# Two of sixteen gathered row blocks per loop are read by one-hot products instead of an indirect DMA

### What does this kernel compute?

```python
feat0 = fe                       # [3125, 8 heads, 16]
f = feat0
for _ in range(5):               # the hops 0 to 4
    msg = f[src] * a[:, :, None] # one row of 128 fp32 per edge, times its attention weight
    agg = segment_sum(msg, dst, num_segments=n)
    f = 0.85 * agg + 0.15 * feat0
...
deg = segment_sum(w_a, dst_a, num_segments=n)     # GCN: weighted adjacency
norm = dinv[src_a] * w_a * dinv[dst_a]
h = segment_sum((x @ W)[src_a] * norm[:, None], dst_a) + b      # three layers
```

### What does the change do?

In hops 1 to 4 the last two items of each loop's sixteen are no longer gathered by GpSimd. In the score stage VectorE compares the items' source keys with all 25 x 125 node keys and makes a one-hot block of 25 x 128 bf16 values per partition for each of the two items (`make_picks`); it is stored to HBM and, in each hop, loaded again by a queue of ScalarE, one loop ahead. At the start of a hop the fp32 table is split into three bf16 tables whose sum is the fp32 value (`split_table`). TensorE then makes the rows of an item as the sum of 25 buckets x 3 parts = 75 bf16 products in the first 128 columns of PSUM bank 7 (`gather_rows`), and VectorE multiplies them by the weights straight from PSUM (`weigh_gathered`). Bank 7 is shared with the matmuls of the adjacency build, which move from the even groups of a loop to the odd ones. GpSimd gathers 14 items per loop in all 51 loops, where before it left the pad items out. The second load of `x` moves from before hop 1 to after hop 4, since its buffer holds a part of the split table.

```diff
-MASKS = 9
+MASKS = 10
+
+ON_PE = 2
+PE_CHUNK = CHUNKS - ON_PE
+SPLIT = 3
+KEY_BASE = 0x3000
+REP = 4
...
+        picks_d = dram("picks_d", (ITERS, ON_PE, P, NB * P), BF16)
...
+        picks = sb("picks", [P, ON_PE, NB, P], BF16)
+        src_row = sb("src_row", [P, ON_PE, P], BF16)
+        node_key = sb("node_key", [P, NB, REP], BF16)
+        node_key_i = picks[:, 1].rearrange("p b e -> p (b e)")[:, 0:2 * NB * REP].bitcast(I32)
+        src_key = picks[:, 0].rearrange("p b e -> p (b e)")[:, 0:KB * P].rearrange("p (k e) -> p k e", e=P)
+        split_high = sb("split_high", [P, NB - 16, SPLIT, F], BF16)
...
+            def load_src_row(r, t):
+                sp.dma_start(src_row[:, t, :], item_src_d[bass.ds(r, 1), t, :].rearrange(
+                    "o e -> (o e)").partition_broadcast(P)).then_inc(src_row_in[t], 16)
...
+                        if k % 2:
+                            t = k // 2
+
+                            sp.wait_ge(picks_made[t], r + 1)
+                            sp.dma_start(picks_d[bass.ds(r, 1), t].rearrange("o p n -> (o p) n"),
+                                         picks[:, t].rearrange("p b e -> p (b e)")).then_inc(picks_out[t], 16)
+                            load_src_row(r + 1, t)
...
-                        for j in range(G - (k == SLOTS - 1 and r0 >= FULL_ITERS)):
+                        if table is tab_he:
+                            here = G - (k == SLOTS - 1 and r0 >= FULL_ITERS)
+                        else:
+                            here = G - (k == SLOTS - 1) * ON_PE
+                        for j in range(here):
                             landed = got if table is tab_he else (got_first, got_second, got, got)[j]
...
                         stage_group(r, k)
+                        if k % 2 == 0:
+                            t = k // 2
+                            act.dma_start(picks[:, t].rearrange("p b e -> p (b e)"),
+                                          picks_d[bass.ds(r, 1), t].rearrange("o p n -> (o p) n")
+                                          ).then_inc(picks_in[t], 16)
...
+            def split_table(n):
+
+                for k in range(BANKS):
+                    b0, b1 = bank_buckets(k)
+                    act.wait_ge(sums_out, n * BANKS + k + 1)
+                    nc.scalar.copy(split_of(b0, b1)[0:BN, :, 0, :], na[0:BN, b0:b1]).then_inc(high_ready, 1)
+                for k in range(BANKS):
+                    b0, b1 = bank_buckets(k)
+                    act.wait_ge(rest_ready, n * BANKS + k + 1)
+                    nc.scalar.copy(split_of(b0, b1)[0:BN, :, 1, :], rest_of(k)).then_inc(mid_ready, 1)
...
+            def gather_rows(s, r, t, building):
+
+                if building:
+                    pe.wait_ge(acc_ready, r * BSLOTS + (steps_before(s) + t + 1))
+                else:
+                    pe.wait_ge(rows_used, r * ON_PE + (picked_before(s) * ON_PE + t))
+                pe.wait_ge(picks_in[t], r * 16 + 16 * (picked_before(s) + 1))
+                for b in range(NB):
+                    for n in range(SPLIT):
+                        mm = nc.tensor.matmul(bank(7, F), picks[0:BN, t, b, :],
+                                              split_of(b, b + 1)[0:BN, 0, n, :],
+                                              start=(b == 0 and n == 0), stop=(b == NB - 1 and n == SPLIT - 1))
+                mm.then_inc(rows_gathered, 1)
+
             def sum_groups(s, r0, r1, building):
+                if s and r0 == 0:
+                    pe.wait_ge(split_ready, s * BANKS)
+                if s and not building:
+                    pe.wait_ge(acc_ready, steps_before(s + 1) + 1)
                 with pe.Fori(r0, r1) as r:
                     for k in range(SLOTS):
-                        if building and k % 2 == 0:
+                        if s and k % 2 == 0:
+                            gather_rows(s, r, k // 2, building)
+                        if building and k % 2:
                             u = k // 2
                             pe.wait_ge(prod_ready, r * BSLOTS + (steps_before(s) + u + 1))
 
-                            pe.wait_ge(acc_ready, r * BSLOTS + (steps_before(s) + u + 1))
+                            pe.wait_ge(rows_used, r * ON_PE + (picked_before(s) * ON_PE + u + 1))
                             for j in range(BG):
                                 mm = nc.tensor.matmul(ps[:, 7 * BANK + j * CELL:7 * BANK + (j + 1) * CELL],
                                                       hot_p[:, u, j, :], prod[:, u, j, :], start=True, stop=True)
...
-            def weigh(r, k):
-
-                rows_ = ga[:, k].rearrange("p g (h d) -> p (g h) d", h=HEADS)
-                by = ex_it[:, bass.ds(item_of(r, k), G), :].rearrange("p g h -> p (g h)").unsqueeze(2).to_broadcast(
-                    [P, G * HEADS, HD])
-                v.tensor_tensor(rows_, rows_, by, ALU.mult).then_inc(msgs_ready, 1)
+            def weigh(r, k, n=G):
+
+                rows_ = ga[:, k, 0:n].rearrange("p g (h d) -> p (g h) d", h=HEADS)
+                by = ex_it[:, bass.ds(item_of(r, k), n), :].rearrange("p g h -> p (g h)").unsqueeze(2).to_broadcast(
+                    [P, n * HEADS, HD])
+                return v.tensor_tensor(rows_, rows_, by, ALU.mult)
+
+            def weigh_gathered(s, r, t):
+
+                dve.wait_ge(rows_gathered, r * ON_PE + (picked_before(s) * ON_PE + t + 1))
+                by = ex_it[:, bass.ds(r * PER_ITER + (PE_CHUNK + t), 1), :].rearrange("p g h -> p (g h)").unsqueeze(
+                    2).to_broadcast([P, HEADS, HD])
+                v.tensor_tensor(ga[:, SLOTS - 1, G - ON_PE + t].rearrange("p (h d) -> p h d", h=HEADS),
+                                bank(7, F).rearrange("p (h d) -> p h d", h=HEADS), by, ALU.mult).then_inc(rows_used, 1)
...
             def message_groups(s, r0, r1):
                 with dve.Fori(r0, r1) as r:
                     for k in range(SLOTS):
                         dve.wait_ge(got_first[k], led_at(s, r))
                         dve.wait_ge(got_second[k], led_at(s, r))
-                        dve.wait_ge(got[k], got_at(s, r, k, r0))
-                        weigh(r, k)
-                        if k < SLOTS - 1 or r1 < ITERS:
-                            r_, k_ = (r, k + 1) if k < SLOTS - 1 else (r + 1, 0)
+                        if k < SLOTS - 1:
+                            dve.wait_ge(got[k], got_at(s, r, k, r0))
+                            weigh(r, k).then_inc(msgs_ready, 1)
+                        else:
+                            weigh(r, k, G - ON_PE).then_inc(msgs_ready, 1)
+                        more = k < SLOTS - 1 or r1 < ITERS
+                        r_, k_ = (r, k + 1) if k < SLOTS - 1 else (r + 1, 0)
+                        if more:
 
                             dve.wait_ge(groups_done, r * SLOTS + (s * GROUPS + k + 2))
                             dve.wait_ge(got_first[k_], led_at(s, r_))
                             onehots(hot, r, k, 1).then_inc(msgs_ready, 1)
-                        if r0 < BUILD_ITERS and k % 2 == 0:
+                        if k % 2 == 0:
+                            weigh_gathered(s, r, k // 2)
+                        if r0 < BUILD_ITERS and k % 2:
                             build_sums(s, r, k // 2)
-                        elif r0 < BUILD_ITERS and (k < SLOTS - 1 or r1 < BUILD_ITERS):
-
-                            dve.wait_ge(got_second[k_], led_at(s, r_))
-                            build_factors(s, r_, k_ // 2)
+                        elif r0 < BUILD_ITERS:
+
+                            if k == 0:
+                                dve.wait_ge(got_second[k_], led_at(s, r_))
+                            build_factors(s, r, k // 2)
+
+            def split_table(n):
+
+                def rests(k):
+                    b0, b1 = bank_buckets(k)
+                    dve.wait_ge(high_ready, n * BANKS + k + 1)
+                    if k >= SLOTS:
+                        dve.wait_ge(split_ready, n * BANKS + k - SLOTS + 1)
+                    v.tensor_tensor(rest_of(k), na[0:BN, b0:b1], split_of(b0, b1)[0:BN, :, 0, :],
+                                    ALU.subtract).then_inc(rest_ready, 1)
+
+                def lows(k):
+                    b0, b1 = bank_buckets(k)
+                    dve.wait_ge(mid_ready, n * BANKS + k + 1)
+                    v.tensor_tensor(split_of(b0, b1)[0:BN, :, 2, :], rest_of(k), split_of(b0, b1)[0:BN, :, 1, :],
+                                    ALU.subtract).then_inc(split_ready, 1)
+
+                for k in range(BANKS + 2):
+                    if k < BANKS:
+                        rests(k)
+                    if k >= 2:
+                        lows(k - 2)
...
+            def make_picks(r, t):
+
+                dve.wait_ge(src_row_in[t], r * 16 + 16)
+                dve.wait_ge(picks_out[t], r * 16 + 16)
+                by = [P, NB, P // REP, REP]
+                v.tensor_tensor(picks[:, t].rearrange("p b (m q) -> p b m q", q=REP),
```

(75 more changed lines are left out.)

### Where does the old version spend its time?

One profiled execution on the slowest core, in us unless ns is written; L12 is line 12 of the kernel. 1 busy time (PEld: TensorE's weight loads), 2 busy tenths in 40 slices (PEclk: granted clock), 3 DMA queues, 4 the chain that ended last, 5 costly groups with the idle time before them and its releaser, 6 DMA issues.

```text
span 6489.3 us, 89996 instructions
## 1 busy us (share of the span) xinstructions
PE 4021.0 (62%) x19868; PEld 3618.8 (56%) x19869; DVE 3634.5 (56%) x7020; ACT 410.7 (6%) x1409; POOL 3899.4 (60%) x4074
## 2 busy tenths in 40 slices
PE   3655544615779989865555545555545555555899
PEld 1444544515678888855544535444544444543899
DVE  7765656688865555545555535555535555544211
ACT  0111111110000000000000000000000000001000
POOL 1577766701057777767777767777776777773000
PEclk9655555558965555555555555565555555556999
DMA  3355566504633333223333323332222233332576
GB/s 75 101 144 156 146 159 138 157 15 147 179 97 78 78 79 79 72 68 78 78 79 79 78 62 79 78 80 78 78 62 78 78 80 78 78 71 83 215 272 231
DMA packets 527258, 671.90 MB, mean 104 GB/s; under 512 B 102531, under 2 KB 411212, under 8 KB 516717
## 3 DMA queue, kind: packets, MB, share of 16 engines
q0 software_dynamic: 143008, 320.73, 19.1%
q1 hardware_dynamic: 373160, 337.55, 17.0%
q10 hardware_dynamic: 11044, 13.10, 0.9%
HBM read 511.17 MB, written 161.03 MB: 104 GB/s over the span
## 4 chain that ended last, share of the span: by engine, by line
POOL 27%; PE 23%; issue 21%; DMA 14%; DVE 11%; ACT 2%; DVEq 1%; POOLq 0%; ACTq 0%; SPq 0%; PEldq 0%; PEld 0%
POOL U L670 27%; DMA U<-tab_f,stage 9%; PE ps L906 7%; PE ps L1120 7%; PE ps L895 5%; DMA U<-edge_fe 2%; DVE gap L1187 2%; PE ps L1008 2%; DMA U<-tab_he,stage 1%; DVE U L1213 1%; DVE U L1556 1%; DVE U L1528 1%; ACT stage L733 1%; DVE ex_it L1434 1%; DVEq L1187 1%
## 5 line engine op out<-in xcount | busy, mean ns | idle before, releaser
L670 POOL DMA_INDIRECT U<-tab_f,stage x3224 | 3054.3, 947 | 1325.6 <-issue 863.6
L906 PE MATMUL ps<-U 128*125 128x128 f32 x8160 | 2006.7, 400 | 1040.4 <-DVE U L1213 1038.5
L906 PEld LDWEIGHTS ps<-U 128*125 128x125 f32 x8160 | 1667.2, 289 | 1174.9 <-issue 1174.9
L1213 DVE TENSOR_TENSOR U<-U,ex_it 128x512 f32<-128x512 f32 x1020 | 715.6, 702 | 1021.1 <-DMA U<-tab_f,stage 1018.8
L1164 DVE TENSOR_TENSOR U<-dloc,iota_p 128x500 f32<-128x500 f32 x1225 | 839.1, 685 | 531.5 <-DMA U<-tab_f,stage 482.2
L670 POOL DMA_INDIRECT U<-tab_he,stage x806 | 792.5, 983 | 444.3 <-issue 237.7
L895 PE MATMUL ps<-gap 128*128 128x125 f32 x2816 | 723.8, 436 | 459.0 <-DVE gap L1187 458.2
L895 PEld LDWEIGHTS ps<-gap 128*128 128x128 f32 x2816 | 627.1, 328 | 545.4 <-DVE gap L1187 543.1
L1008 PE MATMUL ps<-U 125*128 x1632 | 422.4, 440 | 445.4 <-ACT U L786 445.4
L1008 PEld LDWEIGHTS ps<-U 125*128 125x128 f32 x1632 | 363.3, 327 | 504.9 <-issue 504.9
L1198 DVE SCALAR_TENSOR_TENSOR gap<-gap,U,ps 128x125 f32<-128x125 f32 x1408 | 485.2, 345 | 153.3 <-DVE gap L1198 41.2
(11 more groups left out here) (243 smaller groups left out, 2105.9 us busy)
## 6 DMA issues: line engine op xcount, KB each, us to landing
adj<-gap SPq DMA_DIRECT2D x1408, 64.0 KB
edge_fe<-U SPq DMA_DIRECT2D x204, 256.0 KB, 2.5
U<-edge_fe SPq DMA_DIRECT2D x204, 256.0 KB, 3.0
U<-tab_f,stage POOLq DMA_INDIRECT x3224, 2.5
ex_it<-adj SPq DMA_DIRECT2D x30, 1600.0 KB, 6.2
U<-adj SPq DMA_DIRECT2D x30, 1600.0 KB, 6.2
fe_a<-adj SPq DMA_DIRECT2D x15, 1600.0 KB, 6.1
U<-tab_he,stage POOLq DMA_INDIRECT x806, 2.9
```

The source lines that it names most:

```text
L670: pool.indirect_dma_start(to[:, k, j, :], None, table, bass.IndirectOffsetOnAxis(ap=stage[:, k, j:j + 1], axis=0)).then_inc(landed[k], 16)
L906: mm = nc.tensor.matmul(ps[0:BN, bass.ds(b * F, F)], hot[:, k, j, :], ga[:, k, j, :], start=False, stop=False, skip_group_check=True)
L1213: v.tensor_tensor(rows_, rows_, by, ALU.mult).then_inc(msgs_ready, 1)
```

### How fast was the old version?

| what | us |
| --- | --- |
| time, median of three runs (lowest, highest) | 6490.11 (6485.56, 6499.33) |
| span of the profiled execution | 6489.3 |
| TensorE busy (matmul) | 4021.0 (62%) |
| GpSimd busy | 3899.4 (60%) |
| VectorE busy | 3634.5 (56%) |
| ScalarE busy | 410.7 (6%) |
| line 670, 3,224 gathers from `tab_f`, each | 0.947 |
| line 1213, weighing of a group, each | 0.702 |
| line 1164, one-hots of a group, each | 0.685 |

### What was predicted before the run?

Building loops were taken to be bound by one PSUM bank's serial chain, not GpSimd's gathers. Terms 400 (loops) + 50 (hop 1) - 40 (other loops) + 40 (table split) + 30 (one-hots) = 480 us more gave 6970 us, range 6540 to 7550.

### Faster or slower?

Slower: a run takes 0.81% more time than it did.

The kernel after the change takes 6541.51 us (6535.92 to 6547.02) against 6488.30 us for the kernel before on the same chip: a ratio of 1.0081, 95% interval 1.0067 to 1.0095, or 53 us slower. The profiled execution took 6545.2 us.

The account below looks back on a forecast made before the run.

Parts of the forecast that it names:

- the loops of the hops: Building loops of hops 1 to 4: 20 to 26 us each, likeliest 22.3 against 20.0, so 176 x 2.3 = 400 us more.
- What limits the loop: Hops 1 to 4: fewer gathers would save 460 us, but one PSUM bank's steps, strictly in turn, become the limit in building loops.
- The length of the 75 products: TensorE in hops 1 to 4: 128 columns at 0.06 to 0.10 us, so 75 products take 4.5 to 7.5 us, by clock.
- The extra 50 us for hop 1: Hop 1 has further small matmuls, charged at 50 us more.
- The rest of the round: Building loops, behind the 75 products: weighing, factors, next group's weighing and one-hots during the matmuls, sums; some 5.5 us with hand-overs.
- The score stage: Score stage: 102 one-hot blocks on VectorE cost some 30 us in all beyond its slack.
- Hop starts and the last loops: Table split at each hop's start costs about 10 us, 40 in all; the 28 other loops give back about 40.
- The way in which the prediction saw the kernel faster: Bursts hold the clock high, the 75 products take 4 us, a loop 19 us, the kernel about 6400 us; faster 0.16.

### Why was the prediction right in direction and wrong in size?

The prediction was 6970 us, 6540 to 7550, slower with a chance of 0.80. The kernel became slower by 53 us, not by 480; 6541.51 us is the very edge of the range. That it became slower at all was right for another reason than the main one given: the loops of the hops, which were to cost 400 us, became shorter by 46 us, and what made the kernel slower was the score stage, priced at 30 us, which cost 118. So the direction was right by luck.

- **What limits the loop: right.** The prediction said that the 460 us that GpSimd saves by fewer gathers would not appear, because one PSUM bank (bank 7) carries the 75 products of a fetched row, its weighing, the factors, the build matmuls and the sums strictly in turn. A loop with 14 gathers needs 17.5 us of GpSimd and took 19.7 us, against 20.0 before. When the factors alone were moved ahead of the weighing, with all work kept, the kernel fell from 6541.5 to 6334.6 us. That this chain, and not GpSimd, limits the loop is shown from the other side too: with reductions put in place of the VectorE operations that lengthen the gathers (which leaves out the one-hots and the weights), and the chain kept, a gather fell from 1.080 to 0.947 us, the loop stayed at 19.7 us and the kernel took 6519.8 us.

- **The length of the 75 products: mis-sized, and this is the step that failed.** The prediction put them at 4.5 to 7.5 us "by the clock", and a loop likeliest at 22.3 us, which is some 5.65 us for the products and made +400 us. They took 4.36 us, and the loops made -46 us. With the measured length, the prediction's own chain, 2 x (4.36 + 5.5), gives the 19.7 us that a loop took. The price came from the 500-column matmuls of the setup: their busy time divided by their count, 0.29 us each, scaled to 128 columns. In the trace of the kernel before, that stretch (first line: its end columns are clock, DMA share and GB/s) was granted 0.96, and its matmuls come in bursts of four (second line, one burst), each of which waits for VectorE:

```profile
131.60:201.20 69.60, 59.60 (x204) 19.74 (x204) 68.73 (x203) 0.00 (x0) 12.38 (x12) 0.96 0.26 77
...
139.61 1.12 PE L983 MATMUL ps<-U,slide 128*128 128x500 bf16 x4 [0.20 <-DVE U L1418]
```

  So the busy time holds the end of every burst, where no further matmul follows. Where one follows at once, two starts are 215 to 220 ns apart at the high clock, and mostly 410 to 423 ns in the first 5 us, which were granted 0.5. Scaled to 128 columns and taken 75 times this is an estimate of 4.2 us at the one level and 8.0 us at the other; 5.65 us belongs to neither. In the kernel after, the median run of 75 has 55.9 ns from one start to the next. The Trainium skill, "TensorE: Matmul & The Clock Gate", section "Wait — 56ns, not 53.3ns?", gives 55 to 56 ns from one 128-column matmul to the next on a warm clock; the 55.9 ns here agree.

  The clock was the open part of the price. Hop 3 was granted 0.57 before and 0.98 after. TensorE was busy for 54% of it before, in bursts of eight matmuls, and is busy for 74% after, with 75 products without a gap twice a loop. The busy share alone does not tell the level: hop 1 of the kernel before was granted 0.50 with TensorE busy for 90% (721 of 800 us). Which part of the change raised the clock was not tried. The fp32 matmuls gained with it: eight of the build took 2.07 us before and 1.15 us after. The extra 50 us for hop 1 did not appear either (19.55 us a loop).

- **The rest of the round: right.** The prediction put everything but the products at about 5.5 us per round; 9.86 - 4.36 = 5.50 us were measured.

- **The score stage: mis-sized the other way.** The prediction charged 30 us for 102 one-hot blocks "beyond VectorE's slack". The stage grew by 118 us. VectorE did have slack, but its busy time was the wrong measure: each block is an operation of 1.82 us with two inputs in SBUF, and a GpSimd gather that begins under it ends only 0.83 us after it (1.94 us on the mean in place of 0.95). GpSimd sets the pace of that stage, so the delays appear one for one: its gathers took 117 us more in sum, and its idle time between them grew by 3 us. With the operation left out of 50 of the 51 loops and the transfers kept, the stage fell from 1284.0 to 1195.5 us, against 1165.7 before; the cause of the remaining 30 us stays open.

- **Hop starts and the last loops: about right.** The split of the table was put at +40 us; the hop starts became 6.1 us longer each, +24. The loops without the build gave back 39 us, as forecast (40).

The measured sum is -46 - 39 + 24 + 118 = +57 us, beside the 56 us between the two traces. So the main cause of the outcome is twofold: the chain through bank 7 left only 85 of the 460 us that the fewer gathers freed, and the score stage, which prepares the one-hots, lost 118 us, of which the new VectorE operation's hold on the gathers makes 88. The way in which the prediction saw the kernel faster, loops of 19 us with a high clock, was met on its condition, the clock, and to within 0.7 us of the loop; the score stage then decided the sign.

### What carries over to other kernels?

When work moves from a free engine to a chain that shares one buffer, write the chain down step by step and add it up: here 4.36 + 5.50 us twice per loop gave 19.7 us, whatever the relieved engine did, and one reordering, factors before the wait and not after it, was worth 207 us. Take the cost of a matmul burst from the distance of starts that follow each other at once, at either clock level, and not from busy time divided by a count, which holds the waits between bursts; then give the time for both levels. Before VectorE work is called free because VectorE has slack, check whether GpSimd sets the pace beside it and whether the operation reads two inputs from SBUF; one input is no warrant either, as the next section shows.

### What did the runs show of the hardware?

- A GpSimd gather that began while VectorE ran an operation with two SBUF inputs ended 0.82 to 0.83 us after that operation, with a spread of 2 to 5 ns for two of the operations; a gather was not delayed by a `tensor_scalar` of 0.36 us in fp32 (948 ns) or by an operation with one input in PSUM (945 and 956 ns). With reductions of the same length in their place the mean fell from 1.080 to 0.947 us, although 800 KB blocks were still loaded beside them, so these loads did not lengthen the gathers' issue.
- A long operation with one SBUF input can delay a gather too. Each of the six traces has one gather that began under a 1.96 us `tensor_scalar` of the score stage on 6,530 bf16 values per partition (line 1670 of the kernel after); it took 2.19 to 2.20 us each time and ended 0.81 to 0.82 us after that operation.
- Such collisions depend on the phase. The kernel before had the same one-hot operations, and its gathers from `tab_f` took 0.947 us: there GpSimd set the pace, and 8 of 3,224 gathers began under an operation with two SBUF inputs. After the change TensorE and VectorE set the pace, and 981 of 2,856 did.
- Taking the delays out of the hops was worth 22 us where another chain was the limit, and 140 us where that chain had been shortened (there the granted clock of hops 2 to 4 rose too, from at most 0.96 to at least 0.98). A limit that can be read from a trace may be worth nothing until the one in front of it is gone.
